# A retention block over eight images: value loads, a statistics chain, the next image's first strip and the last stage's chunks are moved

## The chip, the cores and the metric

The kernel runs on one core of one Trainium2 chip. Its five engines run side by side and meet only at semaphores: PE (TensorE, matmuls and transposes; the profile shows its weight loads apart, as PEld), DVE (VectorE), ACT (ScalarE), POOL (GpSimd) and SP (SyncE, which here only issues DMAs). The metric is the device time of one launch in microseconds, the median of several.

## What is computed

The input is eight images of 80 x 80 tokens with 256 channels. Each goes through a block with two residuals:

```python
h = layer_norm(x, ln1_g, ln1_b)
q, k, v = jnp.split(h @ qkv_w + qkv_b, 3, axis=-1)
h = retention(q, k, v, decay_h, decay_w, 8)
x = x + (h @ proj_w + proj_b) * gamma
h = layer_norm(x, ln2_g, ln2_b)
return x + gelu(h @ ffn_w1 + ffn_b1) @ ffn_w2 + ffn_b2
```

`retention` has no softmax. Within one line of the image (a row of 80 tokens, or a column of 80) and one head of 32 channels it forms all products q·k, multiplies them elementwise with a table of decays, and applies them to v. This is done along one direction and along the other, and half the sum of both is the result.

## The kernel before

The eight images go one after another through three stages. Everything is float32; a product with a weight is made of three matmuls (high by high, high by low, low by high part), so every activation is first transposed on PE, copied by ACT to its high part (`high_part`) and subtracted by DVE to its low part (`low_part`).

**First stage, by strips.** An image is 25 strips of 256 tokens. In slot s of `a_slot`, PE transposes strip s+1 (L551) and multiplies strip s with the weights of q, k and v (36 matmuls, L559). ACT evicts q and k (`evict_qk`, L806), DVE adds the bias to v (`stage_v`, L977), and SP writes v to memory (L405), since it is later wanted in another layout. Strips are normalised by pairs: DVE takes the moments of a pair in one slot and runs `chain_first`, twelve tiny instructions with a Newton iteration that end in `shift` (L919), in the next; ACT normalises from it (L775). q, k and v of strip 0 share two banks of PSUM with the other strips.

**Chunks.** Retention runs over chunks of five lines: 16 chunks for each of two halves of the channels and two directions, 64 per image, numbered 0 to 63. PE makes a chunk's scores (20 matmul calls, L583, or L612 in a hardware loop over the columns), DVE multiplies them with the decays (`products`, L968), PE applies them to v (`values`, L595 or L624), and ACT stores the result (L792). For half of the chunks POOL then adds the two directions (L482). Before `values`, SP loads the chunk's v (`load_v`, L388). Chunks 0 to 12 are spread over the slots of the first stage.

**Middle stage.** Chunks 13 to 51, one scores and one values at a time. The columns are first copied to a dense tile (`cols`) by ACT and POOL. The list `BETWEEN` gives this order to all engines; SP issues the loads of chunks 13, 14 and 15 after it has written v of strip 24.

**Last stage.** In slot s of `c_slot`, PE does in this order: the projection of strip s (L559 with `w_proj`), the transposes of strip s-2, `values` and `scores` of a chunk if the slot has one, the down product of strip s-3 (L691) and the up product of strip s-2 (L559 with `w_up`). Between them stand, for strip s: POOL's and ACT's split of the retention result (L491, L830), DVE's residual add (L997), its moments and `chain_second` (L928 to L944), ACT's normalisation (L775), gelu (L856) and its high part (L860), and POOL's low part (L510). There are 28 slots, 25 strips and three to run out. The last twelve chunks, 52 to 63, have scores in slots 0 to 11 and values one slot later: `last_slot` takes the smaller of "as late as the sums allow" and "four behind".

`last_stage` puts the next image's first slots between the last ones of this image: its slots -3, -2 and -1 after slots 24, 25 and 26, its slot 0 before slot 27 and its slot 1 after it.

## Time and profile before

| | us |
|---|---|
| median of 3 runs | 3776.04 |
| lowest and highest | 3772.89, 3782.44 |
| the profiled execution | 3765.91 |
| its span, first to last instruction | 3764.1 |

| engine | busy, us | share of the span |
|---|---|---|
| PE | 3551.3 | 94% |
| PEld | 3353.2 | 89% |
| DVE | 2581.6 | 69% |
| ACT | 2145.8 | 57% |
| POOL | 1776.5 | 47% |

The profile covers one execution. A line of its timeline has the start in us from the span's start, the length, the engine, the source line, the operation and its tiles, how many instructions were merged (x), and in brackets how long the engine sat idle before it and whose end released it.
### The profile page before, as it was taken

To read this page: it belongs to the slowest core of one execution; us is meant where nothing else is said; L and a number is where in the kernel's file an instruction comes from. 1 tells how busy PE (TensorE), PEld (TensorE's weight loads), DVE (VectorE), ACT (ScalarE), POOL (GpSimd) and SP (SyncE) were. 2 spreads that over 40 slices of the span, in tenths; PEclk is the share of its full clock that TensorE was granted. 3 is DMA by queue.
4 is the path that set the end of the run, shared out by engine and by line. 5 is a ranking of instruction groups with operands and counts; after the bars stand their busy time and mean duration, and the time that the engine had idled before them with its cause. 6 is when DMAs were issued, how large, how long until landed. Compare 5 with 4: busy or idle time off the path is not lost.

```text
span 3764.1 us, 144732 instructions
## 1 busy us (share of the span) xinstructions
PE 3551.3 (94%) x61812; PEld 3353.2 (89%) x61812; DVE 2581.6 (69%) x7799; ACT 2145.8 (57%) x4170; POOL 1776.5 (47%) x1518
## 2 busy tenths in 40 slices
PE   6989999899998999989999899998999989999899
PEld 6979989799897998979989799887998879998799
DVE  5687656876668665686656866568666686666865
ACT  3555655656556565565655656556565565654655
POOL 0067810678106771067800678006770167702676
PEclk9999999999999999999999999999999999998999
DMA  3332223322233222332233322333223332233321
GB/s 101 99 105 74 77 79 102 105 71 74 88 97 99 70 77 85 99 96 73 74 92 95 94 75 71 93 97 95 76 68 96 99 95 74 71 101 89 96 71 57
DMA packets 408940, 324.62 MB, mean 86 GB/s; under 512 B 27776, under 2 KB 387456, under 8 KB 408448
## 3 DMA queue, kind: packets, MB, share of 16 engines
q1 hardware_dynamic: 408448, 317.71, 28.6%
q8 instruction: 352, 5.77, 0.7%
q14 instruction: 140, 1.15, 0.1%
HBM read 212.75 MB, written 104.86 MB: 84 GB/s over the span
## 4 chain that ended last, share of the span: by engine, by line
PE 82%; DVE 9%; ACT 5%; issue 2%; DMA 1%; POOL 1%; SPq 0%; ACTq 0%; DVEq 0%; POOLq 0%
PE ps L559 44%; PE ps L691 16%; PE ps L595 5%; PE ps L583 5%; PE ps L624 5%; DVE probs L968 5%; PE ps L551 4%; PE ps L612 4%; ACT img L792 2%; ACT img L856 1%; DMA v_own<-v_rows 1%; POOL act_t L510 1%; DVE h_t L957 1%; ACT act_t L860 1%; DVE bn L891 0%
## 5 line engine op out<-in xcount | busy, mean ns | idle before, releaser
L968 DVE TENSOR_TENSOR probs<-ps,decay 80x800 f32<-80x800 f32 (+2 forms) x1024 | 960.2, 977 | 130.3 <-PE ps L612 69.5
L477 POOL COPY cols<-img 128x400 f32<-128x400 f32 x256 | 229.6, 901 | 1455.0 <-PE ps L559 1259.2
L510 POOL TENSOR_TENSOR act_t<-img,act_t 128x512 fp32r<-128x512 f32 x400 | 517.6, 1294 | 403.1 <-ACT act_t L860 384.6
L856 ACT ACTIVATE img<-ps,up_bias 128x256 f32<-128x256 f32 x800 | 332.1, 466 | 653.6 <-PE ps L559 653.6
L559 PE MATMUL ps<-h_t,w_qkv 128*128 128x256 f32 x4800 | 653.2, 289 | 10.2 <-DVE shared L977 7.7
L691 PE MATMUL ps<-w_down,act_t 128*128 128x256 f32 x4800 | 624.1, 286 | 27.7 <-POOL act_t L510 21.6
L691 PEld LDWEIGHTS ps<-w_down,act_t 128*128 128x128 f32 x4800 | 586.0, 191 | 41.5 <-ACT img L856 25.1
L559 PEld LDWEIGHTS ps<-h_t,w_qkv 128*128 128x128 f32 x4800 | 597.2, 192 | 24.7 <-issue 15.2
L559 PE MATMUL ps<-h_t,w_up 128*128 128x256 f32 x4800 | 616.1, 285 | 2.1 <-DVE h_t L957 1.9
L559 PEld LDWEIGHTS ps<-h_t,w_up 128*128 128x128 f32 x4800 | 596.1, 194 | 4.8 <-DVE h_t L957 4.8
L806 ACT ACTIVATE img<-ps,qk_bias 128x256 f32<-128x256 f32 x800 | 332.9, 467 | 277.0 <-PE ps L559 277.0
L957 DVE TENSOR_TENSOR h_t<-ps,h_t 128x512 fp32r<-128x512 f32 x400 | 276.2, 691 | 278.5 <-ACT h_t L771 276.5
L559 PE MATMUL ps<-w_proj,ret_t 128*128 128x256 f32 x2400 | 326.2, 286 | 5.8 <-POOL ret_t L491 5.7
L559 PE MATMUL ps<-w_qkv,h_t 128*128 128x256 f32 x2400 | 329.7, 287 | 0.0
L771 ACT ACTIVATE h_t<-ps 128x512 fp32r<-128x512 f32 x400 | 234.3, 586 | 154.9 <-PE ps L551 154.3
L559 PEld LDWEIGHTS ps<-w_proj,ret_t 128*128 128x128 f32 x2400 | 304.6, 193 | 9.2 <-POOL ret_t L491 7.5
L559 PEld LDWEIGHTS ps<-w_qkv,h_t 128*128 128x128 f32 x2400 | 300.4, 191 | 11.4
L798 ACT ACTIVATE cols<-img 128x400 f32<-128x400 f32 x256 | 238.5, 932 | 120.0 <-PE ps L612 111.6
L1011 DVE TENSOR_TENSOR img<-ps,img 128x512 f32<-128x512 f32 x200 | 138.4, 692 | 211.6 <-PE ps L691 211.0
L977 DVE TENSOR_TENSOR shared<-ps,v_bias 128x512 f32<-128x512 f32 x200 | 138.0, 690 | 211.6 <-PE ps L559 211.4
L612 PE MATMUL ps<-cols 32*80 32x80 f32 x10240 | 267.3, 249 | 16.6 <-ACT cols L798 5.2
L612 PEld LDWEIGHTS ps<-cols 32*80 32x80 f32 x10240 | 230.3, 158 | 55.5 <-issue 30.0
(75 smaller groups left out, 5176.5 us busy)
## 6 DMA issues: line engine op xcount, KB each, us to landing
v_own<-v_rows SPq DMA_DIRECT2D x432, 200.0 KB, 2.8
img<-in_x SPq DMA_DIRECT2D x232, 256.0 KB, 2.8
v_rows<-shared SPq DMA_DIRECT2D x400, 128.0 KB, 2.1
out<-img SPq DMA_DIRECT2D x200, 256.0 KB, 2.1
shared<-in_x SPq DMA_DIRECT2D x168, 256.0 KB, 3.0
shared<-v_rows SPq DMA_DIRECT2D x80, 200.0 KB, 2.5
img<-in_L_conv_ffn_w SPq DMA_DIRECT2D x2, 512.0 KB, 8.4
img<-in_L_conv_qkv_w SPq DMA_DIRECT2D x1, 768.0 KB, 6.5
```

The costliest lines, as they stand in the source:

```text
L477: pool.tensor_copy(by_line(cols[:, i % 2, j]), lines((q_img, k_img)[j], i)).then_inc(copied[ON_POOL], 1)
L510: pool.tensor_tensor(act_t[:, 1, ks], act_f[:, ks], act_t[:, 0, ks].bitcast(F32), ALU.subtract).then_inc(act_lo[half], 1)
L559: last = pe.matmul(o, left(a, k), right(c, k), start=(i == 0), stop=(i == len(terms) - 1))
L583: last = pe.matmul(bank[bank_of(i, e)][:H, l * W:(l + 1) * W], k[rows, l], q[rows, l], start=True, stop=True, skip_group_check=True)
L612: last = pe.matmul(bank[bank_of(FIRST_COL + j, e)][:H, l * W:(l + 1) * W], k[rows, l], q[rows, l], start=True, stop=True, skip_group_check ...
L691: last = pe.matmul(rot[1][:, t * C:(t + 1) * C], act_t[:, a, k, t * P:(t + 1) * P], w_down[:, c, k, :], start=(t == 0 and k == 0 and (a, c ...
L771: act.activation(h_t[:, local % 2, 0], by_chunk_of_c(t_bank), ACT.Copy).then_inc(hi_done, 1)
L798: act.activation(by_line(cols[:, i % 2, j]), lines((q_img, k_img)[j], i), ACT.Copy).then_inc(copied[ON_ACT], 1)
L806: last = act.activation(dst[:, g, s * STRIP:(s + 1) * STRIP], src[:, g * STRIP:(g + 1) * STRIP], ACT.Identity, bias=qk_bias[:, j * KC + g: ...
L856: last = act.activation(act_f[:, k], rot[half][:, i * STRIP:(i + 1) * STRIP], ACT.Gelu, bias=up_bias[:, k:k + 1])
L957: dve.tensor_tensor(h_t[:, local % 2, 1], by_chunk_of_c(t_bank), h_t[:, local % 2, 0].bitcast(F32), ALU.subtract).then_inc(lo_done, 1)
L968: dve.tensor_tensor(probs[:, i % 2, heads].rearrange("p e (l n) -> p e l n", l=LINES), ps[:H, first:last + 1, 0:CH].rearrange("p e (l n) - ...
```

## The change

Four things are moved. No arithmetic is added or left out.

- **Loads of values.** SP issues the loads of chunks 13 and 14 in slot 25 of the first stage, before it waits for v of strip 24 (`EARLY_LOADS`).
- **Chain.** `chain_first` of a pair runs in the slot of its moments where that slot has no chunk of its own (pairs 0, 1, 2, 3, 6, 9 and 10), otherwise one slot later as before.
- **Strip 0 of the next image.** Its operand gets a tile of its own, `h_first`, and its q, k and v go to banks 4, 5 and 6. Its transposes stand in slot 24 of the last stage, q in slot 25, k in slot 26, v in slot 27; DVE's moments and chains of the next image's first two pairs stand in slots 22, 23, 25 and 26. The four loads of its first strips are issued in slot 18 instead of 20.
- **Chunks of the last stage.** `last_slot` now takes the latest slot: scores of chunks 52 to 63 in slots 3, 4, 6, 7, 9, 11, 12, 14, 15, 17, 18 and 20 instead of 0 to 11, values one slot later. Slots 0, 1 and 2 have none, but for the values of chunk 51 in slot 0.

```diff
@@ -81,7 +81,7 @@
     def last_slot(i):
 
         needed = next(s for s in range(STRIPS) if last_chunk_of(min(s + 3, STRIPS - 1)) >= i)
-        return max(min(needed, i - CHUNKS_AHEAD), -1)
+        return needed if i >= CHUNKS_AHEAD else -1
...
@@ -106,6 +106,8 @@
 
     COPIES = {i: (ON_POOL, ON_ACT) for i in range(FIRST_COL, LAST_PASS)}
 
+    EARLY_LOADS = [i for i in range(RING_FIRST, CHUNKS) if last_strip_of(i) < STRIPS - 1]
...
+        h_first = nc.alloc_sbuf_tensor_at("h_first", [P, 2, KC, STRIP], F32R, offset=img_base + ((3 * KC - 1) * N - 2 * KC * STRIP) * 4)
...
+        def h_of(phase, s):
+
+            return h_first if (phase, s) == (0, 0) else h_t[:, (s + phase) % 2]
...
         def last_stage(b, more, a_slot, c_slot):
 
             for s in range(C_SLOTS):
-                if more and s == C_SLOTS - 1:
-                    a_slot(b + 1, 0)
-                c_slot(b, s)
-                if more and C_SLOTS - 4 <= s < C_SLOTS - 1:
-                    a_slot(b + 1, s - (C_SLOTS - 1))
+                c_slot(b, s, more)
             if more:
                 a_slot(b + 1, 1)
...
+                if s == STRIPS:
+                    for i in EARLY_LOADS:
+                        load_v(b, i)
...
             def c_slot(b, s, more):
+                if more and s == C_SLOTS - 1:
+                    a_slot(b + 1, 0)
...
-                if more and s == STRIPS - 5:
+                if more and s == STRIPS - 7:
...
-                    load_v(b, i)
+                    if i not in EARLY_LOADS:
+                        load_v(b, i)
...
@@ -628,61 +642,67 @@
                 last.then_inc(pv_done, 1)
 
             def qkv_bank(s, j):
-                return rot[j % 2] if s == 0 else rot[(3 * s + j + 1) % 2]
+                return bank[4 + j] if s == 0 else rot[(3 * s + j + 1) % 2]
...
+            def transposes_first(b, s):
+                pe.wait_ge(norm1_done, strip_no(b, s) + 1)
+                if t_no(b, 0, s):
+
+                    pe.wait_ge(lo_done, t_no(b, 0, s))
+                transposes(ln1_buffer(s))
+
+            def qk_products(b, s, j, first=False):
+                pe.wait_ge(lo_done, t_no(b, 0, s) + 1)
+                bank_free(b, s, j, first)
+                for g in range(KC):
+                    n = j * C + g * P
+                    last = split_product(qkv_bank(s, j)[:, g * STRIP:(g + 1) * STRIP],
+                                         lambda a, k: w_qkv[:, a, k, n:n + P],
+                                         lambda c, k: h_of(0, s)[:, c, k, :], KC)
+                last.then_inc((q_done, k_done)[j], 1)
+
+            def v_product(b, s, first=False):
+                bank_free(b, s, 2, first)
+                for t in range(T):
+                    last = split_product(qkv_bank(s, 2)[:, t * C:(t + 1) * C],
+                                         lambda a, k: h_of(0, s)[:, a, k, t * P:(t + 1) * P],
+                                         lambda c, k: w_qkv[:, c, k, 2 * C:3 * C], KC)
+                last.then_inc(v_done, 1)
...
+                if more and s >= STRIPS:
+
+                    if s == STRIPS + 2:
+                        transposes_first(b + 1, 1)
+                        v_product(b + 1, 0)
+                    else:
+                        qk_products(b + 1, 0, s - STRIPS)
...
+                    if more and s == STRIPS - 1:
+                        transposes_first(b + 1, 0)
...
+                if more and s in (STRIPS - 1, STRIPS + 1):
+                    normalise_first(b + 1, (s - (STRIPS - 1)) // 2)
...
+                if more:
+                    if s == STRIPS - 1:
+                        high_part(b + 1, 0, 0)
+                    elif s in (STRIPS, STRIPS + 1):
+                        evict_qk(b + 1, 0, s - STRIPS)
+                    elif s == STRIPS + 2:
+                        high_part(b + 1, 0, 1)
+                        for n in (2, 3):
+                            normalise_first(b + 1, n)
...
+            def chain_slot(p):
+
+                return 2 * p - 3 if 2 * p - 3 not in A_SCORES else 2 * p - 2
...
-                if s % 2 == 0 and (s + 2) // 2 < PAIRS1:
-                    chain_first(b, (s + 2) // 2)
+                p = (s + 3) // 2 if s % 2 else (s + 2) // 2
+                if 0 <= p < PAIRS1 and s == chain_slot(p):
+                    chain_first(b, p)
...
+                if more and s == STRIPS + 2:
+                    low_part(b + 1, 0, 1)
+                    stage_v(b + 1, 0)
...
+                if more and s == STRIPS - 1:
+                    low_part(b + 1, 0, 0)
...
+                if more and s in (STRIPS - 3, STRIPS):
+                    moments_first(b + 1, (s - (STRIPS - 3)) // 3)
+                if more and s in (STRIPS - 2, STRIPS + 1):
+                    chain_first(b + 1, (s - (STRIPS - 2)) // 3)
```

PE at the start of the last stage, before: w_proj is the projection, `w_up` the up product, 80x80 a chunk's scores, 32x80 its values, `ident` transposes.

```order
L559 MATMUL ps<-w_proj,ret_t 128x256 x12
L595 MATMUL ps<-probs,shared 32x80 x20
L583 MATMUL ps<-img 80x80 x20
L559 MATMUL ps<-w_proj,ret_t 128x256 x12
L595 MATMUL ps<-probs,v_own 32x80 x20
L583 MATMUL ps<-img 80x80 x20
L559 MATMUL ps<-w_proj,ret_t 128x256 x12
L551 MATMUL ps<-ident,shared 128x128 x4
L595 MATMUL ps<-probs,v_own 32x80 x20
L583 MATMUL ps<-img 80x80 x20
L559 MATMUL ps<-h_t,w_up 128x256 x24
```

And with the change:

```order
L573 MATMUL ps<-w_proj,ret_t 128x256 x12
L609 MATMUL ps<-probs,shared 32x80 x20
L573 MATMUL ps<-w_proj,ret_t 128x256 x24
L565 MATMUL ps<-ident,shared 128x128 x4
L573 MATMUL ps<-h_t,w_up 128x256 x24
L573 MATMUL ps<-w_proj,ret_t 128x256 x12
L565 MATMUL ps<-ident,shared 128x128 x4
L597 MATMUL ps<-img 80x80 x20
```

Three scores and two values have left the space between the first projection and the first up product.

PE at the end of an image's last stage, from slot 24's down product on, before:

```order
L691 MATMUL ps<-w_down,act_t 128x256 x24
L559 MATMUL ps<-h_t,w_up 128x256 x24
L551 MATMUL ps<-ident,shared 128x128 x4
L691 MATMUL ps<-w_down,act_t 128x256 x24
L559 MATMUL ps<-h_t,w_up 128x256 x24
L551 MATMUL ps<-ident,shared 128x128 x4
L691 MATMUL ps<-w_down,act_t 128x256 x24
L559 MATMUL ps<-h_t,w_up 128x256 x24
L551 MATMUL ps<-ident,img 128x128 x8
L559 MATMUL ps<-h_t,w_qkv 128x256 x24
L559 MATMUL ps<-w_qkv,h_t 128x256 x12
L691 MATMUL ps<-w_down,act_t 128x256 x24
```

And with the change, `h_first` being the operand of the next image's strip 0:

```order
L711 MATMUL ps<-w_down,act_t 128x256 x24
L565 MATMUL ps<-ident,img 128x128 x4
L573 MATMUL ps<-h_t,w_up 128x256 x24
L565 MATMUL ps<-ident,shared 128x128 x4
L573 MATMUL ps<-h_first,w_qkv 128x256 x12
L711 MATMUL ps<-w_down,act_t 128x256 x24
L573 MATMUL ps<-h_t,w_up 128x256 x24
L565 MATMUL ps<-ident,shared 128x128 x4
L573 MATMUL ps<-h_first,w_qkv 128x256 x12
L711 MATMUL ps<-w_down,act_t 128x256 x24
L573 MATMUL ps<-h_t,w_up 128x256 x24
L565 MATMUL ps<-ident,img 128x128 x4
```

The next image's q, k and v products no longer follow each other in one piece; each stands ahead of a down product that before followed the transposes directly.

SP from the last strips of the first stage to the first loads of the middle stage, before (v_rows<-shared writes v, v_own<-v_rows and shared<-v_rows load a chunk's v):

```order
L405 DMA v_rows<-shared 128x2x128 x4
L388 DMA v_own<-v_rows 80x5x128
L405 DMA v_rows<-shared 128x2x128 x2
L388 DMA v_own<-v_rows 80x5x128 x2
L388 DMA shared<-v_rows 80x5x128
L388 DMA v_own<-v_rows 80x640 x3
```

And with the change:

```order
L416 DMA v_rows<-shared 128x2x128 x4
L396 DMA v_own<-v_rows 80x5x128 x3
L416 DMA v_rows<-shared 128x2x128 x2
L396 DMA shared<-v_rows 80x5x128
L396 DMA v_own<-v_rows 80x640 x3
```

Two of the loads have moved ahead of the writes of the last strip.

## Rows read from the trace of the kernel before

**Rows 1.** The page's busy times, and the cores' span and mean clock.

```profile
PE 3551.3 (94%) x61812; PEld 3353.2 (89%) x61812; DVE 2581.6 (69%) x7799; ACT 2145.8 (57%) x4170; POOL 1776.5 (47%) x1518
...
core 0: 3764.1 us, clock 0.979
```

**Rows 2.** Timeline of PE, slots in the middle of image 6's last stage.

```profile
3146.84 3.14 PE L691 MATMUL ps<-w_down,act_t 128*128 128x256 f32 x24
...
3156.38 3.14 PE L691 MATMUL ps<-w_down,act_t 128*128 128x256 f32 x24
...
3182.28 3.11 PE L691 MATMUL ps<-w_down,act_t 128*128 128x256 f32 x24
...
3189.96 3.11 PE L691 MATMUL ps<-w_down,act_t 128*128 128x256 f32 x24
```

**Rows 3.** Timeline of PE, from image 6's slot 24 into image 7.

```profile
3265.12 1.60 PE L559 MATMUL ps<-w_proj,ret_t 128*128 128x256 f32 x12
...
3282.53 3.10 PE L691 MATMUL ps<-w_down,act_t 128*128 128x256 f32 x24 [1.49 <-POOL act_t L510]
...
3291.70 0.63 PE L551 MATMUL ps<-ident,img 128*128 128x128 f32 x4 [2.46 <-DVE h_t L957]
...
3302.74 3.11 PE L559 MATMUL ps<-h_t,w_qkv 128*128 128x256 f32 x24 [1.04 <-DVE shared L977]
...
3307.12 0.60 PE L551 MATMUL ps<-ident,img 128*128 128x128 f32 x4
```

**Rows 4.** Middle stages: window, length, busy of PE, PEld, DVE, ACT, POOL, clock.

```profile
2520.00:2604.00 84.00, 72.79 (x3087) 61.94 (x3080) 72.43 (x79) 53.65 (x71) 50.82 (x52) 0.96 0.41 117
...
3445.00:3536.00 91.00, 81.41 (x3108) 69.86 (x3097) 73.28 (x79) 54.31 (x71) 51.74 (x52) 0.85 0.38 108
sum 700.00, PE 611.86 PEld 523.00 DVE 582.65 ACT 431.04 POOL 409.46; mean PE 76.48 PEld 65.38 DVE 72.83 ACT 53.88 POOL 51.18
```

**Rows 5.** Timeline where image 6's middle stage begins, DVE, SP's queue and PE.

```profile
2983.83 3.68 DVE L968 TENSOR_TENSOR probs<-ps,decay 80x400 f32<-80x400 f32 x4 [1.16 <-PE ps L583]
...
2985.94 0.30 SPq L388 DMA_DIRECT2D shared<-v_rows  x1
...
2987.72 0.90 PE L595 MATMUL ps<-probs,v_own 80*32 80x80 f32 x40 [2.31 <-DMA v_own<-v_rows]
...
2995.16 1.64 PE L612 MATMUL ps<-cols 32*80 32x80 f32 x40
```

**Rows 6.** Timeline of PE, full clock in that stage.

```profile
3018.28 0.96 PE L612 MATMUL ps<-cols 32*80 32x80 f32 x40 [0.18 <-ACT cols L798]
```

**Rows 7.** Timeline of PE, start of image 6's last stage.

```profile
3068.05 1.70 PE L559 MATMUL ps<-w_proj,ret_t 128*128 128x256 f32 x12
...
3072.33 1.68 PE L559 MATMUL ps<-w_proj,ret_t 128*128 128x256 f32 x12 [0.87 <-POOL ret_t L491]
...
3082.93 3.14 PE L559 MATMUL ps<-h_t,w_up 128*128 128x256 f32 x24 [0.24 <-DVE h_t L957]
...
3089.60 3.14 PE L691 MATMUL ps<-w_down,act_t 128*128 128x256 f32 x24
```

**Rows 8.** The same first up product in image 1.

```profile
752.85 4.64 PE L559 MATMUL ps<-h_t,w_up 128*128 128x256 f32 x24 [0.24 <-DVE h_t L957]
```

**Rows 9.** Timeline there, image 6: DVE's chain, first and last instruction, and POOL.

```profile
3073.34 0.15 DVE L928 TENSOR_SCALAR ps<-mv 128x2 f32<-128x2 f32 x1
...
3074.82 1.26 POOL L491 TENSOR_TENSOR ret_t<-img,ret_t 128x512 fp32r<-128x512 f32 x1 [0.29 <-ACT ret_t L830]
...
3075.63 0.15 DVE L944 SCALAR_TENSOR_TENSOR shift<-mv,ps 128x2 f32<-128x2 f32 x1
```

**Rows 10.** Timeline, moments of the next image's first pair; a strip's slot; the launch's start.

```profile
3273.08 1.40 DVE L891 BATCH_NORM_STATS2 bn<-img 128x6 f32<-128x256 f32 x4
...
3312.52 0.66 PE L551 MATMUL ps<-ident,shared 128*128 128x128 f32 x4 [0.48 <-ACT shared L775]
...
34.94 1.28 ACT L775 ACT_TABLE_LOAD   x1 [34.94 <-DVE shift L919]
```

More of the change, by code:

```diff
@@ L655, in a_slot @@
-                    if s >= 0:
-                        pe.wait_ge(lo_done, t_no(b, 0, s) + 1)
-                    transposes(ln1_buffer(s + 1))
+                    transposes_first(b, s + 1)
                 if in_image(s):
-                    pe.wait_ge(lo_done, t_no(b, 0, s) + 1)
-                    h = h_t[:, t_no(0, 0, s) % 2]
-                    for j, signal in enumerate((q_done, k_done)):
-                        bank_free(b, s, j, first)
-                        for g in range(KC):
-                            n = j * C + g * P
-                            last = split_product(qkv_bank(s, j)[:, g * STRIP:(g + 1) * STRIP],
-                                                 lambda a, k: w_qkv[:, a, k, n:n + P],
-                                                 lambda c, k: h[:, c, k, :], KC)
-                        last.then_inc(signal, 1)
-                        if j == 0 and s in A_SCORES:
-                            scores(b, A_SCORES[s])
+                    qk_products(b, s, 0, first)
@@ L671, in a_slot @@
+                    if s in A_SCORES:
+                        scores(b, A_SCORES[s])
+                    qk_products(b, s, 1, first)
                     if s in A_VALUES:
                         values(b, A_VALUES[s])
-                    bank_free(b, s, 2, first)
-                    for t in range(T):
-                        last = split_product(qkv_bank(s, 2)[:, t * C:(t + 1) * C],
-                                             lambda a, k: h[:, a, k, t * P:(t + 1) * P],
-                                             lambda c, k: w_qkv[:, c, k, 2 * C:3 * C], KC)
@@ L678, in a_slot, with down @@
-                    last.then_inc(v_done, 1)
-            def down(b, u, after_k):
-                if after_k:
-                    pe.wait_ge(qk_taken, taken_no(b + 1, 0, 1) + 1)
-                else:
-                    pe.wait_ge(gelu_done, up_no(b, u, 1) + 1)
+                    v_product(b, s, first)
+            def down(b, u):
+                pe.wait_ge(gelu_done, up_no(b, u, 1) + 1)
                 for half in range(2):
@@ L723, in c_slot @@
                 if in_image(s - LAG_DOWN):
-                    down(b, s - LAG_DOWN, more and s == C_SLOTS - 1)
+                    down(b, s - LAG_DOWN)
                 if in_image(u):
                     pe.wait_ge(lo_done, t_no(b, 1, u) + 1)
+                    if more and s == STRIPS - 1:
+                        transposes_first(b + 1, 0)
                     if in_image(s):
```

76 lines of the change are left out of this document (38 added, 38 removed).

## The prediction, made before the changed kernel ran

> **What bounds the kernel now.** I read the page's busy times first, then the mean clock, then PE's timeline where one stage goes over into the next. PE is busy 94% of the span [rows 1]; in the middle of the last stage it never waits, a slot without a chunk takes 7.68 us (3189.96 less 3182.28) and one with scores and values 9.54 [rows 2]. So PE's work sets the time there, and moving work inside those stretches is worth nothing. What can be won is PE's idle time and the time at its lower clock: mean clock 0.979 of a span of 3764.1 means 2 x 0.021 x 3764 = 158 us at the lower level [rows 1]. Both sit at three seams of each image.
>
> **1. From one image into the next (7 seams).** From the last projection, 3265.12, to the transposes in slot 2 of the next image, 3307.12, PE takes 42.0 us [rows 3]. Its work there: 36 matmuls took 4.38 (3302.74 to 3307.12), so 12 take 1.46; a slot of 7.68 is 60 of them and a set of transposes, 7.68 - 7.30 = 0.38. Slot 24 is 7.68, slots 25 and 26 without a projection 6.22 each, slot 27's down product 2.92, strips 0 and 1 of the next image 2 x 4.38, and three sets of transposes 1.14: 32.9. The other 9.1 us are waits, of which the rows name POOL's low part of gelu (1.49), DVE's low part (2.46) and DVE's `stage_v` (1.04) [rows 3]; the pair of down products waits twice. With the change 1.46 us of q or k product stands ahead of each down product that waits, the transposes of strip 0 are four products ahead of q, and strip 0's v no longer shares a bank with strip 1's q. All three waits go, and what is late next must be on DVE: it gets two sets of moments (1.40 of statistics each, some 2.0 with the rest [rows 10]) and two chains of 2.4 (3073.34 to 3075.78 [rows 9]) in slots 22 to 26, 8.8 us over five slots in which it has about 6 of 7.7 us to do. In slots 22 and 23 it runs up to 1.1 us late, but its residual add is wanted only before the up product, 4.8 us into the slot. I take 8.5 of the 9.1 us: 7 x 8.5 = **60 us** gained. If DVE is late after all and half stays, it is 28; the whole is 64.
>
> **2. From strips to the middle stage (8 seams).** `values` of chunk 13 waits 2.31 us for its v, which SP had issued only after strip 24's v [rows 5]. Behind it the matmuls for scores take 1.64 us where later they take 0.96 [rows 5, 6]: the clock has fallen to 1.2 GHz. How long it stays down differs. The middle stage of image 5 took 84 us at a mean clock of 0.96, that of image 7 took 91 us at 0.85 [rows 4]: 2 x 0.04 x 84 = 6.7 us and 2 x 0.15 x 91 = 27.3 us at the lower level. So 20.6 us more of it cost 7 us, 0.34 us each. The eight stages together took 700 us, 87.5 on average [rows 4]. Without any low stretch one would take 84 - 0.34 x 6.7 = 81.7; eight of them 654, so the low clock costs 46 us. With the change v of chunks 13 and 14 is issued some 6 us earlier, and landed when PE asks. What is late next: DVE, which multiplies two chunks in 3.68 us from 2983.83 on [rows 5], so `values` of 13 can start at 2985.75, 2.0 us earlier, and chunk 15, whose load stays at 2985.94 [rows 5] and lands some 2.5 us on, is wanted at 2989.5. That is 8 x 2.0 = 16 us, and up to 46 more if the clock stays up. Does it? Two short holes, 0.7 and 0.4 us, are left where there were 0.7 and 2.3. I take it that one or two of eight seams still fall, at 46/8 = 5.8 us each: 16 + 46 - 9 = 53, less some 3 because a full chunk's work is then bound by DVE: **50 us**. Bounds: 16 (all still fall) and 62.
>
> The Trainium skill ("TensorE: Matmul & The Clock Gate", Terms) prices throttled time at its share of lost clock, half here. By that, the 46 us would be more, about 68, since rows 4 hold 46/0.34 = 135 us at the lower level. The rows say 0.34, because DVE and ACT keep their own pace beside PE; the sum goes by the rows.
>
> **3. Chain, and the launch's start.** In the first slots of each image the transposes of an even strip wait for ACT, 0.48 [rows 10], and with the hand-overs a slot runs 1.1 us long, twice an image. With the chain one slot earlier DVE does moments and chain in one piece, 2.0 + 2.4, and `stage_v` behind it comes late for the next k product, by my count of that slot 0.65 us. Gain 2 x (1.1 - 0.65) = 0.9 an image, 7 in all (bounds: 0, if the new wait equals the old, and 18). At the launch ACT waits until 34.94 for the first chain [rows 10]; it now runs before the weights are prepared, 2.3 us off the path. Sum **9 us**.
>
> **4. Start of the last stage (8 seams).** This part costs. From the first projection, 3068.05, to the first up product, 3082.93, PE takes 14.88 us [rows 7]. The path there isn't PE's: it is projection, DVE's residual add, moments, chain (2.44 [rows 9]), ACT, POOL's low part (1.26 [rows 9]), transposes. The chunks of slots 0 to 2 only fill holes, though they delay the path, as DVE does `products` before its chain. Walked with the rows' durations and no chunk: projection 0 at 3068.05; add, moments and chain run through to 3074.3 instead of 3075.8; projection 1 still at 3072.33, behind POOL [rows 7]; POOL's low part of strip 2 ends at 3076.1 as now, so projection 2 starts at 3076.13; DVE's second chain ends at 3078.85; the transposes' high and low part at 3080.3. The up product starts at 3080.3, 2.6 us earlier. But three scores and two values, 2.5 x 1.86 = 4.4 us by the difference of the slots [rows 2], have left this stretch for slots in which PE has no hole. Net 1.75 us lost an image, 14 in all. Then the clock. Today the first up product ran in 4.64 instead of 3.14 in some images [rows 7, 8]; five of eight lose 1.5. The new stretch has holes of 1.8, 2.1 and 2.0 us where the old had 0.9, 1.0, 0.6 and 1.4, so I expect a fall in every image and some of it on the path: 2.5 us an image instead of 0.9, 13 more. Sum **-27 us**. Bounds: -10 (clock as today, up product a little earlier than walked), -42 (low throughout: projections and up product all slower).
>
> [...]
>
> Later slots: moved chunks find DVE, ACT and POOL as loaded as slots 3 to 11 were, which ran without waits. The loads of the next image's strips two slots earlier wait for nothing and cost nothing.
>
> **Sum.** 60 + 50 + 9 - 27 = 92 us. The profiled execution took 3765.9, so 3674 against it; it lay 10 us under the median of 3776.0, and against that I forecast **3684 us**, 2.4% less.
>
> **Rivals.**
> - *The clock still falls behind the first chunks* (0.25). For it: the rows show a fall after 2.3 us of idle, and two short holes are left. Against it: holes of 0.2 us at every chunk in the full-clock stretch did nothing [rows 6]. Then part 2 is 16: 92 - 34 = 58, **3718**.
> - *DVE is late at the end of the stage* and part 1 gives only 28 (0.12): 60 us, **3716**.
> - *The start of the last stage costs little* (0.09): part 4 is -10 and part 2 its full 62: 121, **3655**.
> - *Slower: the sums come too late* (0.04). A chunk's sum now is made one slot before ACT splits its strip. POOL ends the add about 7.8 us after a slot's projection starts; ACT wants it 10.1 after. If POOL slips by more than those 2.3 us, each of 12 chunks in 8 images holds the next projection. It decides the sign from 92/96 = 0.96 us a chunk, that is 3.3 us of slip; at 5 us it is 96 x 2.7 = 259, **3943**.
>
> **Chances.** Forecast 0.50, rivals 0.25, 0.12, 0.09 and 0.04. The range 3655 to 3735 takes in the first three rivals and the bound of part 4 (3684 + 15), and in part two misses together; it leaves out the slow case and clocks that fall everywhere. A measurement can tell about 0.3%, 11 us, from no change. Faster by more 0.93, within it 0.03, slower 0.04.
>
> **What would show it.** Part 1: at the seam 33 to 34 us from the last projection to slot 2's transposes, no wait of down products above 0.3. Part 2: no wait on the load of v at chunk 13, middle stages near 81 us at clock above 0.97. Part 3: waits on `stage_v` in slots 2 and 4 in place of those on `shift`. Part 4: first projection to first up product 12.3 us at full clock, up to 15 at the lower, last stages with no new waits from slot 3 on. Wrong if the middle stages still start at half clock, or if projections in slots 6 to 22 wait for POOL.

## The result and the profile after

| | kernel before | changed kernel |
|---|---|---|
| median of the runs | 3774.7 us (4 runs) | 3737.5 us (4 runs, 3732.6 to 3748.3) |
| ratio, 95% interval | | 0.990 [0.987, 0.992] |
| span of the profiled execution | 3764.1 us | 3739.1 us |
| mean granted clock in it | 0.979 | 0.974 |

The change saves 1.0%, 37 us by the medians and 25 by the two profiled executions. The forecast was 3684 us, range 3655 to 3735. The page's busy times of the changed kernel, which answer to [rows 1]:

```profile
PE 3556.5 (95%) x61812; PEld 3360.0 (90%) x61812; DVE 2606.1 (70%) x7799; ACT 2148.1 (57%) x4170; POOL 1776.0 (47%) x1518
```

I cut both spans at the same instructions of PE: the first scores after a first stage, the first projection, the first down product, the last projection, and the transposes in slot 2 of the next image.

| stretch | before | after | difference | forecast |
|---|---|---|---|---|
| launch up to image 0's first such scores | 189.9 | 185.3 | -4.6 | -2.3 |
| first stage, 7 images | 138.3 each | 136.9 each | -10 | -7 |
| middle stages, 8 | 699.2 | 695.3 | -4 | -50 |
| first projection to first down product, 8 | 179.8 | 166.4 | -13 | +27 together |
| from there to the last projection, 8 | 1402.8 | 1454.3 | +52 | |
| last projection to slot 2, 7 seams | 41.8 each | 35.3 each | -46 | -60 |

One term is missing almost whole, and two are off in size. Each shows in a view.

**The middle stages.** The timeline of PE at the entry to image 6's, where [rows 5] had the wait of 2.31 us for v:

```profile
2954.45 0.96 PE L597 MATMUL ps<-img 32*80 32x80 f32 x40 [0.68 <-DVE probs L1012]
2955.86 0.90 PE L609 MATMUL ps<-probs,v_own 80*32 80x80 f32 x40 [0.45 <-DVE probs L1012]
...
2957.66 0.90 PE L609 MATMUL ps<-probs,v_own 80*32 80x80 f32 x40
...
2960.82 1.64 PE L626 MATMUL ps<-cols 32*80 32x80 f32 x40 [2.27 <-issue]
2962.39 1.56 PE L638 MATMUL ps<-probs,shared 80*32 80x80 f32 x40
```

The wait for v is gone and chunk 13 waits 0.45 us for its products. Behind two more groups stands a hole of 2.27 us whose cause is "issue": PE's engine is idle, and no semaphore held it. L626 is the first group inside PE's hardware loop (`nc.Fori`). Behind the hole the groups take 1.64 and 1.56 us instead of 0.96 and 0.90, the level of 1.2 GHz. All 8 images have such a hole at this place, 1.96 to 3.79 us; before, image 6's was 0.43, at half clock. The windows of the middle stages of images 6 and 7 and the sum over all eight (columns as in [rows 4]):

```profile
2952.81:3038.79 85.98, 74.03 (x3081) 63.28 (x3081) 72.74 (x78) 53.92 (x71) 51.06 (x52) 0.94 0.40 114
3412.70:3503.84 91.14, 79.93 (x3081) 68.57 (x3081) 72.91 (x78) 54.41 (x71) 51.25 (x52) 0.87 0.38 107
sum 695.29, PE 600.54 PEld 513.33 DVE 582.15 ACT 431.75 POOL 408.38; mean PE 75.07 PEld 64.17 DVE 72.77 ACT 53.97 POOL 51.05
```

So "issue" took the place of DMA. What it is shows in the DMA queues of two short windows, 2955 to 2957.8 and 2957.8 to 2959.2 (packets, MB, share of the engines): no packet of the instruction queue in the first, one of 16 KB in the second, at 2957.89, while PE works off its last group ahead of the loop.

```profile
q1 hardware_dynamic: 610, 0.33, 44.2%
...
q1 hardware_dynamic: 170, 0.34, 87.5%
q8 instruction: 1, 0.02, 5.2%
```

The branch into the loop has a row of its own in the trace (count, shortest, median and longest in ns, start of the first and of the last). Image 6's in the changed kernel, and in the kernel before:

```profile
L778 PEldq COMPARE_BRANCH  x1: 2312/2312/2312, 2958.1 to 2958.1; - x1
```

```profile
L750 PEldq COMPARE_BRANCH  x1: 958/958/958, 2990.8 to 2990.8; - x1
```

PE's sequencer, which reads the instructions and hands them to the engine, stays at the branch until 2.5 to 3.0 us after the packet's start, in all 8 images of both kernels, and the loop's first product comes 2.9 to 3.4 us after it. What differs is when the sequencer arrives: in the kernel before 0.7 to 2.6 us behind the packet's start, in the changed kernel from 0.7 us behind it to 1.1 us ahead of it. What sets the packet's start isn't shown; it isn't the branch alone.

A second hole of this kind stands at the end of these stages, inside the last `values` group, which the trace splits into 25 and 15 products. Image 6:

```profile
3038.38 0.48 PE L609 MATMUL ps<-probs,v_own 80*32 80x80 f32 x15 [1.82 <-issue]
```

It is 1.22 to 1.82 us in all 8 images, 11.7 in sum. In the kernel before it was 0.74 to 1.01 in five of them, 4.5 in sum. A packet of the instruction queue starts at 3035.94, 2.4 us ahead of the product behind the hole.

**The seam.** The timeline of PE in slots 23 and 24 of image 6, which answers to [rows 3]:

```profile
3240.61 1.60 PE L573 MATMUL ps<-w_proj,ret_t 128*128 128x256 f32 x12
...
3242.46 3.10 PE L711 MATMUL ps<-w_down,act_t 128*128 128x256 f32 x24
3247.69 0.63 PE L565 MATMUL ps<-ident,img 128*128 128x128 f32 x4 [2.13 <-DVE h_t L1001]
```

The three waits of [rows 3] are gone, and the transposes of strip 0 wait 2.13 us in all seven seams. DVE is late. Its timeline and POOL's there:

```profile
3240.89 0.16 DVE L943 TENSOR_SCALAR var_eps<-mv 128x4 f32<-128x4 f32 x1
...
3241.09 1.25 DVE L946 TENSOR_SCALAR rstd<-var_eps 128x4 int32<-128x4 int32 x1
3242.37 0.16 DVE L950 TENSOR_TENSOR newton<-rstd 128x4 f32<-128x4 f32 x1
3242.57 1.14 DVE L951 TENSOR_TENSOR newton<-newton,neg_half 128x4 f32<-128x4 f32 x1
3243.74 1.21 DVE L952 SCALAR_TENSOR_TENSOR rstd<-newton,rstd 128x4 f32<-128x4 f32 x1
3244.99 0.16 DVE L950 TENSOR_TENSOR newton<-rstd 128x4 f32<-128x4 f32 x1
...
3246.18 0.16 DVE L958 SCALAR_TENSOR_TENSOR shift<-mv,rstd 128x4 f32<-128x4 f32 x1
```

```profile
3241.01 2.69 POOL L524 TENSOR_TENSOR act_t<-img,act_t 128x512 fp32r<-128x512 f32 x2 [1.22 <-ACT act_t L899]
3243.65 1.29 POOL L483 TENSOR_TENSOR img<-img,down_bias 128x512 f32<-128x512 f32 x1
```

Three instructions on four numbers per partition take 1.14 to 1.25 us where their like take 0.16, and they end at 3242.34, 3243.71 and 3244.95. POOL's three instructions beside them end at about 3242.3, 3243.70 and 3244.94. The chain took 5.4 us (3240.89 to 3246.34) instead of 2.4. The Trainium skill ("SBUF — State Buffer", SBUF: two separate sides) has an exclusive lock on a port pair that DVE and GpSimd share. Of a DVE instruction with two SBUF inputs, or in a two-port mode, and a GpSimd instruction that reads SBUF, whichever starts first holds the pair to its end and the other is blocked. The trace agrees: the three held instructions end within 0.04 us of POOL's.

**The last stage.** A slot with one group of a chunk, image 6 (it was 7.68 without and 9.54 with two groups [rows 2]), and the start of the stage, which answers to [rows 7]:

```profile
3038.79 2.70 PE L573 MATMUL ps<-w_proj,ret_t 128*128 128x256 f32 x12
...
3043.61 1.70 PE L573 MATMUL ps<-w_proj,ret_t 128*128 128x256 f32 x12 [0.80 <-POOL ret_t L505]
3047.44 1.70 PE L573 MATMUL ps<-w_proj,ret_t 128*128 128x256 f32 x12 [2.13 <-POOL ret_t L505]
...
3051.39 4.45 PE L573 MATMUL ps<-h_t,w_up 128*128 128x256 f32 x24 [1.81 <-DVE h_t L1001]
...
3166.49 3.14 PE L711 MATMUL ps<-w_down,act_t 128*128 128x256 f32 x24
...
3175.14 3.14 PE L711 MATMUL ps<-w_down,act_t 128*128 128x256 f32 x24
```

First projection to first up product is 12.6 us in image 6, as walked (12.3), and 12.2 to 15.3 over the eight. A slot with one group takes 8.65, so one group alone costs 0.97 and two together 1.86.

### The profile page after: what moved, and what is told of

Its sections match the earlier page's. It is cut to its first block, busy times and chain, and to the rows that moved or that the text cites. A ratio compares the mean times of both kernels' runs of the same rounds, so it can differ in the third digit from the quotient of the medians.

```text
span 3739.1 us, 144931 instructions
## 1 busy us (share of the span) xinstructions
PE 3556.5 (95%) x61812; PEld 3360.0 (90%) x61812; DVE 2606.1 (70%) x7799; ACT 2148.1 (57%) x4170; POOL 1776.0 (47%) x1518
## 4 chain that ended last, share of the span: by engine, by line
PE 85%; DVE 8%; ACT 3%; issue 2%; POOL 1%; SPq 0%; DMA 0%; ACTq 0%; DVEq 0%; POOLq 0%
PE ps L573 45%; PE ps L711 16%; PE ps L597 5%; PE ps L609 5%; PE ps L638 5%; DVE probs L1012 5%; PE ps L565 5%; PE ps L626 4%; ACT img L820 2%; DVE bn L930 0%; DVE rstd L952 0%; DVE newton L951 0%; POOL ret_t L505 0%; ACT cols L826 0%; SPq L468 0%
## 5 line engine op out<-in xcount | busy, mean ns | idle before, releaser
L573 PE MATMUL ps<-h_t,w_up 128*128 128x256 f32 x4800 | 621.4, 287 | 11.7 <-DVE h_t L1001 11.7
L573 PE MATMUL ps<-h_t,w_qkv 128*128 128x256 f32 x4608 | 627.0, 288 | 2.3 <-DVE shared L1021 0.2
L573 PEld LDWEIGHTS ps<-h_t,w_qkv 128*128 128x128 f32 x4608 | 569.4, 190 | 14.6 <-issue 5.0
L573 PE MATMUL ps<-w_proj,ret_t 128*128 128x256 f32 x2400 | 337.3, 292 | 26.7 <-POOL ret_t L505 26.7
L573 PEld LDWEIGHTS ps<-w_proj,ret_t 128*128 128x128 f32 x2400 | 314.8, 199 | 31.9 <-POOL ret_t L505 30.5
L573 PE MATMUL ps<-w_qkv,h_t 128*128 128x256 f32 x2304 | 317.0, 287 | 0.0
L626 PE MATMUL ps<-cols 32*80 32x80 f32 x10240 | 268.0, 250 | 32.6 <-issue 19.5
L573 PEld LDWEIGHTS ps<-w_qkv,h_t 128*128 128x128 f32 x2304 | 288.3, 191 | 11.4
L626 PEld LDWEIGHTS ps<-cols 32*80 32x80 f32 x10240 | 231.0, 159 | 70.9 <-issue 44.7
```

What stands on the lines that cost most here:

```text
L573: last = pe.matmul(o, left(a, k), right(c, k), start=(i == 0), stop=(i == len(terms) - 1))
L626: last = pe.matmul(bank[bank_of(FIRST_COL + j, e)][:H, l * W:(l + 1) * W], k[rows, l], q[rows, l], start=True, stop=True, skip_group_check ...
```

## The experiments

Twelve kernels; each ratio is to the kernel before on the same chip, whose median was 3774.5 to 3779.9 us there. Differences to the changed kernel are between medians taken at different times, and hold to about 5 us.

**1. Last stage's chunks put back** (`last_slot` as before, in the changed kernel).

```diff
-        return needed if i >= CHUNKS_AHEAD else -1
+        return max(min(needed, i - CHUNKS_AHEAD), -1)
```

> The changed kernel with one part undone: the last stage's chunks stand in the slots in which the kernel before had them (slots 0, 1, 2 and so on again). In the traces, from the first projection to the last stage's last one, the changed kernel takes 38 us more than the kernel before (start -13.4, rest +51.6). Theory A (the moved chunks cost what the two traces show, and nothing else hangs on them): 38 us back, 3737 - 38 = 3700 us, with the stretch from the first projection to the first down product at 22 to 23 us again in each image and the rest of the stage at 175.4. Rival B (the forecast's own term: the later chunks save 27 us): this kernel is 27 us slower than the changed one, 3765. Rival C (the 38 us belong to the next image's strip-0 work in the last three slots, not to the chunks): no change, 3733 to 3741.

Measured 3703.2 us, ratio 0.980 [0.978, 0.983]: 34 us under the changed kernel. The traces: 175.2 to 175.5 us from the first down product on (181.7 to 182.0 in the changed kernel), 21.5 to 24.3 for the start. Theory A holds. Rival B of this run and of the next turns the forecast's term round: the forecast had the later chunks cost 27 us. The hole in the last `values` group of the middle stages shrinks too, from 11.7 us in sum to 4.9 (idle time of cause "issue" at L609).

**2. The same edit alone, in the kernel before.**

```diff
-        return max(min(needed, i - CHUNKS_AHEAD), -1)
+        return needed if i >= CHUNKS_AHEAD else -1
```

> The kernel before with one part of the change alone: the last stage's chunks in the slots of the changed kernel. Theory A (each chunk that has a slot to itself costs about 0.97 us of scores or values on TensorE's path, and the early slots give less back; the changed kernel measured +38 us against the kernel before over these stretches, the undo gave 34): the kernel before becomes 34 to 38 us slower, 3811 us. Rival B (the forecast): 27 us faster, 3748. Rival C (the loss comes from these slots together with the new work of the seam): within 5 us of 3774.

Measured 3800.3 us, 1.006 [1.004, 1.009], that is 24 us slower (16 to 32). By stretches: start -18, rest +52, middle stages -8, the seams as before. The net of the first two, 33, agrees with the undo; the middle stages' 8 are of the size by which single executions differ there. The hole in their last group grows here, from 5.7 us in sum to 12.1 (idle time of cause "issue" at L595): it goes with the later chunks in both kernels. Not a gain in either kernel.

**3. The next image's small chain in PSUM**, so that none of its steps has all its operands in SBUF; one copy brings the result back.

```diff
+                if in_psum:
+                    ve, y = (bank[7][:, CH + (2 + n) * T:CH + (4 + n) * T] for n in (0, 2))
...
-                    for step in (lambda: dve.tensor_tensor(t, y, y, ALU.mult),
-                                 lambda: dve.tensor_tensor(t, t, nh, ALU.mult),
+                    for step in (lambda: dve.tensor_tensor(t, y, nh if in_psum else y, ALU.mult),
+                                 lambda: dve.tensor_tensor(t, y if in_psum else t, t if in_psum else nh, ALU.mult),
...
+                if in_psum:
+                    dve.tensor_copy(rstd[:, 0:tiles], y).then_inc(root_taken, 1)
...
-                    chain_first(b + 1, (s - (STRIPS - 2)) // 3)
+                    chain_first(b + 1, (s - (STRIPS - 2)) // 3, True)
```

> The changed kernel with one change: VectorE's chain of small steps for the next image's pairs 0 and 1, at the end of the last stage, reads and writes its values in a PSUM bank, so that no step has all of its operands in SBUF; the result goes back to SBUF with one copy more. Theory A (three of these steps take 1.14 to 1.25 us instead of 0.16 because they end only with GpSimd's instruction that runs beside them, over the SBUF port that the two share): the chain in slot 23 falls from 5.3 us to about 2.5, the 2.13 us wait of the transposes in slot 24 goes or falls under 0.3, and 7 seams give 7 x 2 = 14 us, 3723 us. Rival B (the steps are held by something else, the semaphore between them or GpSimd's own queue): the long steps stay long in PSUM, 3737. Rival C (VectorE is early after all but another wait ends last): chain short, time within 3 us of 3737.

Measured 3715.9 us, 0.983 [0.981, 0.986], 22 us under the changed kernel. DVE's timeline in slot 23: the three steps that were long (the last two of the first Newton step), and the chain's last instruction.

```profile
3227.19 0.17 DVE L948 TENSOR_SCALAR ps<-ps 128x4 int32<-128x4 int32 x1
...
3227.59 0.16 DVE L953 TENSOR_TENSOR newton<-ps,newton 128x4 f32<-128x4 f32 x1
3227.78 0.17 DVE L954 SCALAR_TENSOR_TENSOR ps<-newton,ps 128x4 f32<-128x4 f32 x1
...
3229.25 0.15 DVE L962 SCALAR_TENSOR_TENSOR shift<-mv,ps 128x4 f32<-128x4 f32 x1
```

POOL's there:

```profile
3227.11 2.69 POOL L524 TENSOR_TENSOR act_t<-img,act_t 128x512 fp32r<-128x512 f32 x2 [1.21 <-ACT act_t L899]
```

No step is long though POOL works beside them, the chain is 2.4 us, the 2.13 us wait has gone, and every seam takes 32.98 us instead of 35.3: 7 x 2.3 = 16 us. Theory A holds. The middle stages are as long as in the changed kernel (695.0 us against 695.3), and the start of the last stage is 8 us shorter (158.8 against 166.4). The edit doesn't touch that start. With the later chunks it takes 17.6 to 22.9 us an image in the traces of runs 2 and 3 and of the changed kernel, so the other 6 us are more likely chance than gain. With the chain in PSUM the seam is 8.8 us shorter than in the kernel before, near the 8.5 of the forecast.

**4. PE's hardware loop written out as straight code.**

```diff
-                with nc.Fori(FIRST_COL // VBUF, LAST_PASS // VBUF, engines=bass.OrderedEngineSet([mybir.EngineType.PE]),
-                             head_slot={mybir.EngineType.PE: 0}) as four:
...
+                for i in range(FIRST_COL, LAST_PASS):
+                    scores(b, i)
+                    values(b, i - 1)
```

> The changed kernel with TensorE's hardware loop over the ring and the column chunks written out as straight code, same order, same arithmetic. Theory A (the 2.27 us hole of cause 'issue' ahead of the loop's first score products is the fetch of the loop's instructions, which TensorE's sequencer asks for only when it gets to the branch): the hole goes in all 8 images, 8 x 2.3 = 18 us, 3719 us; if the granted clock stays up with it, up to 46 us more, 3673. Rival B (the hole is something that straight code has as well, since its instructions have to be fetched too): holes of the same kind stand elsewhere in the middle stages, and the time is within 4 us of 3737. Rival C (the 'issue' hole hides a wait that the trace doesn't name): the hole stands where it stood, 3737.

Measured 3849.9 us, 1.019 [1.017, 1.021]: 112 us slower than the changed kernel, all of it in the middle stages (96.3 to 105.5 us each, sum 808). None of the three outcomes was it: rival B had such holes elsewhere, but at no cost. Waits of PE over the whole kernel, by line (us in total, times, longest):

```profile
PE ps L597 <- issue: 55.5, 61, 2.9
PE ps L609 <- issue: 36.4, 56, 1.8
```

The instruction queue in image 6's middle stage, with the loop in the changed kernel and without it here:

```profile
q8 instruction: 7, 0.11, 0.5%
```

```profile
q8 instruction: 25, 0.41, 1.8%
```

So the loop spares 18 fetches of 16 KB an image, and without it PE runs out of instructions every few groups. The rival that straight code has such holes too is right, and more than that: it has 117 of them, 92 us. The run supports the fetch as what "issue" is here, and rules the cure out.

**5. The edits 1, 3 and 4 together.**

> The three edits of the runs beside it in one kernel: the last stage's chunks where the kernel before had them, TensorE's loop written out, the next image's small chain in PSUM. Theory (the three causes are apart and add up): 38 + 18 + 14 = 70 us under the changed kernel, 3667 us, and up to 46 us less where the clock stays up in the middle stages. Rival (they share one cause, the granted clock, or the one's gain is taken by the other's wait): more than 10 us short of the sum of the three single runs.

Measured 3800.7 us, 1.007 [1.005, 1.009]. From the single runs: 3737 - 34 - 22 + 112 = 3794. They add within 7 us. The 3667 expected had run 4's sign wrong: the written-out loop outweighs what the other two give.

**6. The early loads alone, in the kernel before.**

```diff
+                if s == STRIPS:
+                    for i in EARLY_LOADS:
+                        load_v(b, i)
...
                 for i in BETWEEN:
-                    load_v(b, i)
+                    if i not in EARLY_LOADS:
+                        load_v(b, i)
```

The expectation names slot 17 and `values` 14; what the edit moves are the loads of chunks 13 and 14, in slot 25.

> The kernel before with one part of the change alone: the loads of values 14 are issued at the start of slot 17 of the first stage instead of after it. The forecast gave this part 50 us (16 for the 2.31 us wait, the rest from a granted clock that stays up). Theory A, from the trace of the changed kernel: the wait goes, but TensorE's sequencer now gets to the hardware loop with less work queued ahead of it, and the fetch of the loop's instructions (about 3 us from the branch to the first product) shows as a hole of about 2.3 us of cause 'issue' where it was 0.4 us; the clock falls in the middle stages as before: 0 to 6 us saved, 3769 to 3775 us. Rival B (the forecast's term): 3725 us. Rival C (the early transfers hold up the first stage's own): slower by 3 to 10 us.

Twelve runs, median 3759.5 us, 0.994 [0.993, 0.996]: 21 us saved (15 to 28), neither the 0 to 6 of A nor the 50 of B. At the loop's entry its trace has a hole of 1.94 to 2.88 us in all 8 images, as A says. Yet the clock comes back sooner on average than in the kernel before: mean clock 0.981 over its runs, against 0.974 for that kernel. (The trace is of the fastest of the twelve, 3738.8 us: its middle stages sum to 676 us, and are no measure of the gain.) Why the clock comes back sooner stays open. Image 7's entry, where the row names DVE as the last releaser, though PE's last wait for DVE was the 0.45 us three groups earlier:

```profile
3428.13 0.90 PE L601 MATMUL ps<-probs,v_own 80*32 80x80 f32 x40 [0.45 <-DVE probs L974]
...
3432.76 1.64 PE L618 MATMUL ps<-cols 32*80 32x80 f32 x40 [1.94 <-DVE probs L974]
3434.33 1.56 PE L630 MATMUL ps<-probs,shared 80*32 80x80 f32 x40
```

**7. Wide products ahead of the loop** (their result is read by nobody), in the changed kernel.

```diff
+                for k in range(20):
+                    pe.matmul(t_bank[:, 0:STRIP], w_qkv[:, 0, 0, 0:P], w_qkv[:, 0, 1, 0:STRIP], start=True, stop=True)
                 with nc.Fori(FIRST_COL // VBUF, LAST_PASS // VBUF, engines=bass.OrderedEngineSet([mybir.EngineType.PE]),
```

> The changed kernel with 20 wide products (128 x 256, into a PSUM bank that is free there, their result read by nobody) ahead of TensorE's hardware loop in the middle stage, so that its queue is full while the loop's instructions are fetched. At full clock they take about 20 x 0.133 = 2.7 us. Theory A (the hole of 2.27 us is the fetch's latency, hidden by what is queued, and the granted clock falls because of that hole): hole under 1 us, clock up through most of the middle stages, the price of the filler (about +1 us in each image) outweighed: 3695 to 3725 us. Theory B (the hole is the fetch's latency, but the clock falls for another reason, the many small products and short waits of this stage): hole under 1 us, the mean granted clock of the middle stages still 0.90 to 0.95, 3737 + 8 x 1.2 = 3747 us. Rival C (the hole is no latency that queued work hides): hole 2.3 us as before, 3737 + 21 = 3758 us.

Measured 3712.6 us, 0.983 [0.980, 0.986]: 25 us faster than the changed kernel, with 21 us of work added. PE's timeline in image 7:

```profile
3399.13 0.90 PE L609 MATMUL ps<-probs,v_own 80*32 80x80 f32 x40
3399.96 2.64 PE L779 MATMUL ps<-w_qkv 128*128 128x256 f32 x20
3402.53 0.96 PE L626 MATMUL ps<-cols 32*80 32x80 f32 x40
```

No hole at the entry above 0.20 us in any image, and what follows of the middle stages runs at a clock of 0.95 to 1.00, six of eight at 0.99 or more. Theory A: the hole is latency that queued work hides, and the clock stays up without it.

**8. Ten instead of twenty.**

> The changed kernel with 10 wide products instead of 20 ahead of the hardware loop: 1.3 us of queued work. Theory A (latency hidden by what is queued; about 3.1 us from the branch to the first product, of which 0.8 are hidden without a filler): a hole of about 1.0 us is left. Does a hole of that size let the clock fall? If yes: middle stages at 0.90 to 0.95, 3737 + 8 x (1.3 - 1.3) = 3737 us. If no: clock 0.97 or more, 8 x 1.3 = 10 us under the 3713 us of the run with 20, 3703 us. Rival (the filler works by its length, not by closing the hole): in between, 3725.

Measured 3710.7 us, 0.983 [0.979, 0.987], about as much; the traced execution is the slowest of the four, 3721.8. Holes of 0.19 to 1.18 us are left at the entry, and behind none of those does the clock fall at once. In images 0 and 2 it falls some 8 us later, behind a hole of 1.29 us in the loop, and these two middle stages are the longest. Image 2:

```profile
1121.02 1.07 PE L626 MATMUL ps<-cols 32*80 32x80 f32 x34 [1.29 <-issue]
1122.02 1.56 PE L638 MATMUL ps<-probs,v_own 80*32 80x80 f32 x40
```

That hole doesn't decide it alone: with the same 1.29 us the clock falls in image 2 of run 7, and not in image 4 of run 9 or image 0 of run 12.

**9. Twenty, six groups earlier, ahead of `values` 12.** The expectation says three groups and `values` 13; the edit puts them right behind the last strip's products.

> The changed kernel with the same 20 wide products put ahead of values 13, three groups earlier, so that the queue is as short as in the changed kernel when TensorE's sequencer gets to the hardware loop. They cost 20 x 0.133 = 2.7 us in each image. Theory A (the clock falls because of the hole at the loop's entry): the hole of 2.3 us stays, the mean granted clock of the middle stages is 0.90 to 0.95 as in the changed kernel, 3737 + 8 x 2.7 = 3759 us less the 8 x 1.1 us of waits for VectorE that the filler covers = 3750 us. Theory B (wide products as such keep the clock up, wherever they stand): clock 0.97 or more, 3715 to 3730 us.

Measured 3717.0 us, 0.986 [0.981, 0.990]. I expected the hole to stay and the time to be 3750; B's 3715 to 3730 came true. But the hole did not stay: it is 0.28 to 0.36 us in five images, 1.03 in one, and 1.33 and 1.98 in two. An entry of the first kind, its image's branch (its packet starts at 2481.00), and the entry with 1.33:

```profile
2484.16 0.96 PE L626 MATMUL ps<-cols 32*80 32x80 f32 x40 [0.36 <-issue]
```

```profile
L780 PEldq COMPARE_BRANCH  x1: 407/407/407, 2483.4 to 2483.4; - x1
```

```profile
2945.24 0.96 PE L626 MATMUL ps<-cols 32*80 32x80 f32 x40 [1.33 <-DVE probs L1014]
...
2947.06 1.59 PE L626 MATMUL ps<-cols 32*80 32x80 f32 x40
```

Only behind the 1.33 and the 1.98 does the half clock follow at once. So this run doesn't part hole from width; it agrees with the hole image by image. Where the hole is short, the packet of instructions starts 2.1 to 2.6 us ahead of the branch, which then lasts 0.3 to 0.4 us; in the other three images it starts 0.7 to 1.4 us ahead, and the branch lasts 1.1 to 2.0. So the packet doesn't wait for the branch. Why it starts so early in five images stays open.

**10. The filler in the kernel before**, whose v still comes late.

> The kernel before with the 20 wide products ahead of its hardware loop; its loads of values 14 are late, so values 13 still waits 2.31 us for its v some 4 us earlier. Theory A (the clock falls after any hole of 2 us there, the v wait as well as the fetch): the clock falls as before in the middle stages, 3775 + 8 x (2.7 - 0.4) = 3793 us. Theory B (only the hole at the loop's entry matters, since small products follow it): clock 0.97 or more in the middle stages, 3750 us. This tells whether the early loads are needed for the clock at all.

Measured 3769.0 us, 0.998 [0.997, 1.000], between the two; mean clock 0.985 over its runs, against 0.974 for the kernel before. Image 6:

```profile
2988.24 1.30 PE L595 MATMUL ps<-probs,v_own 80*32 80x80 f32 x40 [2.05 <-DMA v_own<-v_rows]
...
2992.53 3.91 PE L751 MATMUL ps<-w_qkv 128*128 128x256 f32 x20
2996.37 0.96 PE L612 MATMUL ps<-cols 32*80 32x80 f32 x40
```

The wait for v brings the clock down by itself, and the filler is where it comes back, having run in large part at half clock (3.91 instead of 2.64 us; 2.8 to 4.6 over the images). The clock is up for most of the rest of the stage, but the wait is still there and the filler costs more: for the time, both holes have to go.

**11 and 12. Chunks and chain together, without and with the filler.**

> The changed kernel with the last stage's chunks where the kernel before had them and with the next image's small chain in PSUM; TensorE's hardware loop as it is. The single runs gave 34 us and 21 us under the changed kernel. Theory (they add up, since one lies in slots 0 to 21 of the last stage and the other in its last four): 3737 - 55 = 3682 us, ratio to the kernel before 0.975. Rival (the chain's 21 us hold 5 us of chance in the clock of the middle stages, where the traces show only 7 x 2.28 = 16 us): 3687.

> The changed kernel with the last stage's chunks where the kernel before had them, the next image's small chain in PSUM, and the 20 wide products ahead of TensorE's hardware loop. Theory (the filler's gain lies in the middle stages alone and adds to the others): 3680 - 25 = 3655 us, middle stages at a granted clock of 0.97 or more. Rival (the clock that the filler keeps up there is lost at the start of the last stage, since with the old slots more work stands in that stretch): 3665 to 3680.

Measured 3680.3 us, 0.975 [0.971, 0.978], and 3653.5 us, 0.969 [0.965, 0.973]. The sums from the single runs were 3682 and 3655. The last is the fastest: 3.1% under the kernel before and, by the two ratios, 2.1% under the changed one. Its mean clock was 0.996 in the profiled execution. An entry:

```profile
2893.47 2.65 PE L779 MATMUL ps<-w_qkv 128*128 128x256 f32 x20
2896.49 0.96 PE L626 MATMUL ps<-cols 32*80 32x80 f32 x40 [0.37 <-issue]
```

## Why the prediction was wrong

The direction was right, the size was not: 92 us forecast, 37 measured (25 between the profiled executions).

**Part 2, the middle stages, is the step that failed.** "I take it that one or two of eight seams still fall" stood on two holes of 0.7 and 0.4 us being all that is left. The wait for v went as forecast, from 2.31 to 0.45 us, in all 15 us over the eight images. But the prediction walked DVE and SP and not PE's own instruction stream. The loop's first product came 2.9 to 3.4 us after the start of its packet of instructions in both kernels. In the kernel before, PE stood waiting for v and then had half-speed groups queued, and that covered it: the entry's hole was 0.43 us or less in seven of eight images. With PE on time the same latency is a hole of 2 us and more, 18 us more in sum than before, and the clock falls in 8 of 8 images. The hole in the last group took another 7 us; by runs 1 and 2 it comes with the moved chunks, a cost that part 4 didn't have either. Against that the stages spent less time at the lower level, about 103 us instead of 126 by their mean clocks.

That is the rival "the clock still falls" (0.25), only its 16 us for the wait weren't paid out either: 4 us are left of 50. Measured for the edit alone: 21 us. The missing part can be had: closing the entry's hole gave 25 us (run 7) and 27 (12 against 11), so the early loads and a covered entry together are worth 46 to 48.

The price of 0.34 us for each us at the lower level holds. Between the middle stages of 84.3 us at 0.96 and 91.1 at 0.87 the same reckoning gives 6.8 us for 2 x (0.13 x 91.1 - 0.04 x 84.3) = 16.9 us, 0.40, and 0.8 of the 6.8 us are longer holes at the loop's entry and in the last group. By the Trainium skill ("TensorE: Matmul & The Clock Gate", Terms) it would be half; these rows lie under that.

**Part 1, the seams, was mis-sized: 46 of 60 us.** The three waits went. The step "two chains of 2.4 ... up to 1.1 us late" took the chain's length from a place where its operands are partly in PSUM. POOL worked beside it there too (from 3074.82, [rows 9]), and nothing was held. In slot 23, with all operands in SBUF, it took 5.4 us, and PE waited 2.13. With the chain in PSUM the part is 46 + 16 = 62 us, so the rest of that walk was sound.

**Part 4, the last stage, was mis-sized: -38 instead of -27 us, inside its bounds.** The walk of the start was right at full clock (12.6 us against 12.3), and the clock did fall there in every image, as expected (image 6's up product took 4.45 us). What was off is the term of 4.4 us for the moved groups. The product is wrong to begin with: 2.5 x 1.86 is 4.65, which makes the term 2 us larger over the eight images. Up to the first down product three scores and three values left, not three and two: in slot 3 `values` 54 and `scores` 55 went and `scores` 52 came. And a group alone costs 0.97 where the prediction took half of 1.86. From the first down product on, 8 slots with two groups and one with one became 5 and 13: 21.9 us of groups instead of 15.9. Measured 6.45 us more an image.

**Part 3, chain and launch, gave more than forecast: 15 us of 9**, within its bounds. The launch gave 4.6 instead of 2.3, the first stages 1.5 an image instead of 0.9: the waits of 0.48 for ACT are gone, and slots 2 and 4 run 0.37 us over the slot between them (5.12 and 5.11 against 4.74), where the walk had 0.65.

**Later slots** have no new waits, so the slower rival (sums too late) did not come.

## What to carry over

Walk a change through every resource that a late engine had been hiding, the engine's own instruction stream too: here the entry of a hardware loop cost its fetch as soon as the engine was on time, and straight code of many small products paid more of it. Before small work goes beside another engine's, look at which operands it has in SBUF. A hole counts twice when the clock falls behind it. And work moved out of holes into full slots costs its whole length.

## What the runs showed of the hardware

- PE's instructions come in packets of 16 KB over a DMA queue. The branch into the hardware loop lasted until 2.5 to 3.0 us after the start of such a packet in all 8 images of the kernel before and of the changed kernel. A hole of 1.9 to 3.8 us at the entry was seen in all 8 images of each of runs 6 and 11 and of the changed kernel. Written out, the same loop cost 14 us an image.
- VectorE's instructions on 128 x 4 values in SBUF, one with a single input among them, took 1.14 to 1.25 us beside GpSimd's; the same with an operand in PSUM took 0.16 to 0.17 (run 3).
- In the middle stages the clock fell in every hole of 1.94 us or more at the loop's entry or within 2 us behind it, likewise behind the one of 1.33, and not at once behind those of 1.18 us and less in runs 7 to 9 and 12. Adding 2.6 us of wide products to each image made the kernel 25 us faster (run 7).
